# DLRM tower on one core: first block's row numbers from TensorE, a ring of 24 masks, last block folded by tile

## The chip, the core and the metric

One core of a Trainium2 chip. The time is that of one execution on the device in microseconds (us), the median of several. TensorE multiplies, VectorE, ScalarE and GpSimd work on elements, SyncE (SP) issues DMAs; each engine runs its own list of instructions in order and waits on semaphores. TensorE's clock has two levels, 1.2 and 2.4 GHz.

## The reference

For each of 2,048 samples, 26 rows of 128 numbers are taken out of 26 tables and put beside 128 dense features: 27 vectors. All 351 dot products between two of them go, with the dense features (twice), into a tower of three layers.

```python
e = stack([tbl_f[ids[:, f]] for f in range(26)], axis=1)
combined = concatenate([dense[:, None, :], e], axis=1)          # 2048 x 27 x 128
interactions = einsum('bfd,bgd->bfg', combined, combined)
z = concatenate([dense, interactions[:, iu, ju]], axis=1)       # upper triangle, 351
h = concatenate([z, dense], axis=1)                             # 607
h = maximum(h @ W_top1 + b_top1, 0)                             # 512
h = maximum(h @ W_top2 + b_top2, 0)                             # 256
y = h @ W_top3
```

Seventeen tables have 1,250 to 125,000 rows; nine small ones, of 1,000 or 1,250 rows, are the `KEPT` tables.

## The kernel before

The batch is cut into 8 blocks of 256 samples, a block into 2 tiles of 128. All arithmetic is in 32 bits; where TensorE needs its fast format, a number is split into a high and a low part (`_hi`, `_lo`), made by a cast on ScalarE and a subtraction on VectorE.

**Gathered tables.** GpSimd issues one indirect DMA for each tile and each of 17 tables (272 in all) into `rows`, which has room for three tiles. TensorE turns them with `transposes(t, g)` in five groups, and ScalarE and VectorE copy them into `X` (`groups_out`).

**Kept tables.** The nine small tables lie in SBUF, 8 or 10 chunks (rows `chunks * p + c` on partition p) of 125 partitions. A row is selected by a product with a one-hot mask: `select(n, j)` runs for table j of block n, chunk after chunk, two matmuls each (`table_hi`, `table_lo`). A mask says where the sample's id, less `chunks * p`, equals c. These differences are the *row numbers*: a DMA broadcasts the ids of two tables (a *pair* k, 512 ids of 4 bytes) to 125 partitions (`load_ids`), ScalarE's `row_numbers(k)` subtracts `chunks * p` and writes them into a PSUM bank of `ID_BANKS`, and VectorE's `mask(i, c)` compares them with c into `onehot`, a ring of `RING` = 20 masks; i counts tables over all blocks, 9 a block. A mask waits until the one 20 before it is used (`s_used`). `s_hot` counts tables whose masks are all made; a select waits for all masks of its table. In block 0 the last two masks of each table come from ScalarE (`last_masks(j)`, which reads the same broadcast ids).

**Block 0** also loads the tables (`load_raw`, two DMAs a table on SP's queue) and splits them: `split_table(j)` on ScalarE (cast, line 393) and on VectorE (line 537). ScalarE's order in block 0 is, for each j: `split_table(j + 3)`, `select_out(0, j)` (copy of the selected rows into `X`), every second time `row_numbers`, `last_masks(j + 2)`, and from j = 3 on `groups_out(0, j - 3)`; then `row_numbers(6)`, `split_weights`, `groups_out(1, ...)`. SP's order is: ids of tile 0, `shift`, list of pair 0, table 0, other ids, table 1, list of pair 1, dense tile 0, identity, tables 2 to 8 with lists 2 and 3 between them, dense tiles 1 and 2; then, once five tables are split, the weights, then the list of pair 4 and all later ones, each when its buffer (`ID_BUFS` = 4) is free.

**The rest of a block.** `gram` makes the dot products of each sample out of `X` in four units (two a tile) of 128 small matmuls; VectorE's `fold` writes the upper triangle, column after column (26 transposes of 32 x 32 pieces, both tiles at once), into `pairs`; `pair_transposes` turns it for layer 1, whose products stand between the selects of the next block. TensorE's order in block n is: selects 2 to 8 of block n with the transposed pairs and layers 1 and 2 of block n - 1 between them, then the Gram units with layer 3 and selects 0 and 1 of block n + 1 between them. VectorE makes the masks of table 4 in two parts, `AHEAD` = 4 of them before the fold and the others after it.

**The end.** After the last Gram unit: fold, `pair_transposes`, `last_layer1`, `last_layer2`, `layer3`, store.

## Time and profile before

| | us |
|---|---|
| median of 3 runs | 411.98 (411.71 to 412.4) |
| the profiled execution | 408.39 |
| its span, first to last instruction | 406.6 |

TensorE (matmuls) is busy for 347.1 us of the span, VectorE for 300.4, GpSimd for 263.7 and ScalarE for 179.5. The mean granted clock of TensorE over the span is 0.950 of full speed. In the views "PE" is TensorE's matmuls, "PEld" its weight loads, "DVE" VectorE, "ACT" ScalarE, "POOL" GpSimd, and a name with a small q is the engine's issuing queue. Most executions lie within 0.3% of each other; the profiled one is compared with itself and timed runs with timed runs.

### The profile page before, as it was taken

The numbers are of one execution on the slowest core, as the hardware profiler recorded it, in microseconds if no ns is written. First come the engines' busy times: TensorE is split into PE (matmuls) and PEld (weight loads), VectorE is DVE, ScalarE is ACT, GpSimd is POOL, SyncE is SP. The second block draws the span as 40 slices with busy tenths as digits, with TensorE's granted clock in tenths as the row PEclk, the third lists the DMA queues.
The fourth block names the chain that finished last, engine by engine and source line by source line (L and its number), as shares of the span: only waits on it lengthen the run. The fifth ranks groups of instructions, "written<-read, shape, count | busy, mean of one in ns | idle before, by whom it ended". The sixth has DMA issues, their size and how long they took to land.

```text
span 406.6 us, 14441 instructions
## 1 busy us (share of the span) xinstructions
PE 347.1 (85%) x6256; PEld 313.8 (77%) x6256; DVE 300.4 (74%) x908; ACT 179.5 (44%) x298; POOL 263.7 (65%) x276
## 2 busy tenths in 40 slices
PE   0426809889999999999999999999989999999957
PEld 0325808778978898889978997889778997899656
DVE  0646838879968996889878995899679978894251
ACT  3436938624542454244444444145424443344412
POOL 5777777777777777777777777777777777200000
PEclk9965868899999999999999999999999999999978
DMA  7997645324333333233332333243323322100000
GB/s 149 244 239 195 177 139 137 86 55 104 89 88 81 80 84 92 75 80 95 99 89 62 91 92 87 55 104 85 92 81 79 86 54 57 27 2 2 5 2 0
DMA packets 20999, 35.95 MB, mean 88 GB/s; under 512 B 7655, under 2 KB 10351, under 8 KB 20936
## 3 DMA queue, kind: packets, MB, share of 16 engines
q0 software_dynamic: 8704, 17.84, 19.5%
q1 hardware_dynamic: 12232, 17.19, 14.5%
q8 instruction: 49, 0.80, 0.8%
q14 instruction: 14, 0.11, 0.1%
HBM read 35.01 MB, written 0.01 MB: 86 GB/s over the span
## 4 chain that ended last, share of the span: by engine, by line
PE 68%; DVE 14%; DMA 6%; ACT 5%; issue 5%; SPq 2%; ACTq 0%
PE ps L676 16%; PE ps L729 14%; PE ps L677 14%; PE ps L713 12%; PE ps L698 8%; DVE onehot L573 7%; DVE pairs L607 5%; DMA ids_i<-in_ids_kept 4%; DMA raw<-in_tbl 3%; PE ps L763 2%; PE ps L777 1%; ACT ps L350 1%; SPq L282 1%; DVE pairs_T_lo L537 1%; ACT X L346 1%
## 5 line engine op out<-in xcount | busy, mean ns | idle before, releaser
L338 POOL DMA_INDIRECT rows<-in_tbl,idx x272 | 263.5, 969 | 84.9 <-issue 80.5
L573 DVE TENSOR_SCALAR onehot<-ps 125x256 fp32r<-125x256 f32 x590 | 201.2, 414 | 9.9 <-ACT ps L350 8.0
L676 PE MATMUL ps<-onehot,table_hi 125*128 125x256 f32 x608 | 162.5, 302 | 43.3 <-DVE onehot L573 18.7
L676 PEld LDWEIGHTS ps<-onehot,table_hi 125*128 125x128 f32 x608 | 121.0, 199 | 50.9 <-issue 28.3
L677 PE MATMUL ps<-onehot,table_lo 125*128 125x256 f32 x608 | 155.1, 291 | 0.0
L677 PEld LDWEIGHTS ps<-onehot,table_lo 125*128 125x128 f32 x608 | 121.3, 199 | 0.0
L413 ACT COPY X<-ps 128x256 f32<-128x256 f32 x72 | 48.3, 694 | 120.6 <-PE ps L677 68.6
L713 PE MATMUL ps<-X 128*32 128x26 f32 x4096 | 58.1, 195 | 6.6 <-issue 4.3
L713 PEld LDWEIGHTS ps<-X 128*32 128x32 f32 x4096 | 45.7, 111 | 23.3 <-issue 14.2
L534 DVE COPY X<-ps 128x512 f32<-128x512 f32 x28 | 33.5, 1195 | 37.5 <-PE ps L698 37.5
L346 ACT COPY X<-ps 128x384 f32<-128x384 f32 (+1 forms) x52 | 54.5, 1056 | 12.7 <-PE ps L698 11.0
L698 PE MATMUL ps<-ident,rows 128*128 128x128 f32 x288 | 46.2, 283 | 3.1 <-ACT X L346 2.3
L607 DVE STREAM_TRANSPOSE pairs<-ps 128x64 f32<-128x64 f32 x208 | 31.4, 221 | 19.1 <-PE ps L713 18.8
L698 PEld LDWEIGHTS ps<-ident,rows 128*128 128x128 f32 x288 | 32.8, 143 | 5.1 <-issue 3.4
L350 ACT ACTIVATE ps<-ids_i,shift 125x512 f32<-125x512 int32 (+1 forms) x44 | 27.0, 628 | 12.8 <-DMA ids_i<-in_ids_kept 12.8
L537 DVE TENSOR_TENSOR table_lo<-raw,table_hi 125x1024 fp32r<-125x1024 f32 (+1 forms) x9 | 11.6, 1288 | 23.5 <-ACT table_hi L393 23.5
L729 PE MATMUL ps<-pairs_T_hi,w1p_hi 123*128 123x256 f32 (+1 forms) x84 | 23.8, 283 | 0.0
L729 PE MATMUL ps<-pairs_T_lo,w1p_hi 123*128 123x256 f32 (+1 forms) x84 | 23.6, 281 | 0.0
L729 PE MATMUL ps<-pairs_T_hi,w1p_lo 123*128 123x256 f32 (+1 forms) x84 | 23.6, 281 | 0.0
L442 ACT ACTIVATE h_hi<-ps 128x256 fp32r<-128x256 f32 x32 | 12.3, 384 | 23.5 <-PE ps L729 18.5
L450 ACT ACTIVATE h<-ps,b_sb 128x256 f32<-128x256 f32 x16 | 7.6, 474 | 27.3 <-PE ps L729 25.0
L729 PE MATMUL ps<-h_hi,w_hi 128*128 128x256 f32 x56 | 19.2, 343 | 0.0
(54 smaller groups left out, 286.1 us busy)
## 6 DMA issues: line engine op xcount, KB each, us to landing
ids_i<-in_ids_kept SPq DMA_DIRECT2D x36, 250.0 KB
rows<-in_tbl,idx POOLq DMA_INDIRECT x272
raw<-in_tbl SPq DMA_DIRECT2D x7, 448.0 KB
raw<-in_tbl SPq DMA_DIRECT2D x2, 560.0 KB
rows<-in_dense SPq DMA_DIRECT2D x16, 64.0 KB, 3.2
w1d<-in_w SPq DMA_DIRECT2D x2, 256.0 KB, 5.7
w_raw<-in_w SPq DMA_DIRECT2D x1, 512.0 KB, 13.7
w1p<-in_w SPq DMA_DIRECT2D x2, 246.0 KB
```

What stands on the lines that cost most here:

```text
L338: nc.gpsimd.indirect_dma_start(out=rows[:, t % SLOTS, GATHERED.index(col), :], out_offset=None, in_=tables[col - 1], in_offset=bass.Indire ...
L346: return nc.scalar.copy(dst, src)
L350: return nc.scalar.activation(dst, src, func, bias=shift[0:ROWS_P, at_c:at_c + 1])
L413: nc.scalar.copy(X[:, :, 1 + KEPT[j]], selected(j)).then_inc(s_sel_out, 1)
L534: return nc.vector.tensor_copy(dst, src)
L573: made = nc.vector.tensor_scalar(onehot[0:ROWS_P, q % RING, :], ps[0:ROWS_P, ID_BANKS[i // 2 % 2], half], float(c), None, ALU.is_equal)
L607: nc.vector.transpose(pairs[:, :, a:a + 32], src).then_inc(s_fold, 1)
L676: nc.tensor.matmul(selected(j), table_hi[0:ROWS_P, AT[f] + c, :], hot, start=c == 0, stop=False)
L677: nc.tensor.matmul(selected(j), table_lo[0:ROWS_P, AT[f] + c, :], hot, start=False, stop=c == last_c).then_inc(s_used, 1)
L698: last = nc.tensor.transpose(ps[:, TR_BANKS[t % 2][g], j * TILE:(j + 1) * TILE], rows[:, t % SLOTS, GATHERED.index(col), :], ident[:, :])
L713: last = nc.tensor.matmul(ps[32 * s:32 * s + 32, GRAM_BANKS[u], j * COLS:(j + 1) * COLS], X_flat[:, a:a + 32], X[:, b, 0:COLS], start=True ...
L729: last = nc.tensor.matmul(dst, w, x, start=s, stop=e)
```

## The change

Three parts.

**A. Row numbers of block 0.** The five pairs that hold block 0's tables (and the first table of block 1) are no longer broadcast. Ten lists of 256 ids are loaded onto ten partitions beside a row of ones, and TensorE makes the row numbers: `pick` holds, for list i, -`chunks * p` in row 0 and a one in row 1 + i, so one matmul gives id - `chunks * p` on 125 partitions. It does so twice, into `ID_BANKS` for VectorE and into `ID_BANKS_ACT` for ScalarE's `last_masks`. `pick_raw`, `pick_r`, `first_i` and `first_r` lie in slots 1 and 2 of `rows`, so dense tiles 1 and 2 and GpSimd's gathers of tiles 1 and 2 wait until they are read. Later pairs are broadcast as before, with two buffers instead of four.

**B. Ring and waits.** `RING` is 24; `s_hot` counts masks, and a select waits for four masks at a time (`STEP`), then in block 0 for ScalarE's two. All masks of table 4 are made before the fold; those of table 5 are split around `pairs_T_rest`. In later blocks `row_numbers(pair)` stands ahead of `select_out(n, 0)` to `(n, 3)`.

**C. Last block.** `last_fold(t, i)` folds one tile at a time, 26 instructions for each; tile 0's wait for its own two Gram units alone.

```diff
-RING = 20
-AHEAD = 4
-ID_BUFS = 4
+RING = 24
+STEP = 4
+PE_PAIRS = (NS + 1) // 2
+ID_BUFS = 2
-SHIFTS = [(8, 0), (10, 0), (8, 6), (8, 7), (10, 8), (10, 9)]
+SHIFTS = [(8, 0), (10, 0), (0, 6), (0, 7), (0, 8), (0, 9)]
+ID_BANKS_ACT = [5, 6]
...
             sp.dma_start(idx[:, 0, :], ids_v[:, 0]).then_inc(s_idx0, 16)
+            sp.dma_start(pick_raw[:, :, :], pick).then_inc(s_pick, 16)
+            sp.wait_ge(s_ones, 1)
+            sp.dma_start(first_i[1:, :], ids_lists_v[0:FIRST]).then_inc(s_first, 16)
+            load_raw(0)
             sp.dma_start(shift[:, :], shifts).then_inc(s_shift, 16)
-            load_ids(0)
-            load_raw(0)
...
             load_raw(1)
-            load_ids(1)
...
             for i in range(2, NS):
                 load_raw(i)
-                if i < ID_BUFS:
-                    load_ids(i)
+            sp.wait_ge(s_pick_r, 1)
             load_dense(1)
+            for k in range(PE_PAIRS, PE_PAIRS + ID_BUFS):
+                load_ids(k)
...
-            load_dense(2)
...
             sp.dma_start(w2_raw[:, :, :], w2.rearrange("(m p) n -> p m n", p=P)).then_inc(s_w2, 16)
+            sp.wait_ge(s_idp_pe, PE_PAIRS)
+            load_dense(2)
...
+                if t == 1:
+                    pool.wait_ge(s_pick_r, 1)
+                if t == SLOTS - 1:
+                    pool.wait_ge(s_idp_pe, PE_PAIRS)
...
+                act.wait_ge(s_idp_pe, j // 2 + 1)
...
-                    last = shifted(apart[0:ROWS_P, c, :], ids_i[0:ROWS_P, j // 2 % ID_BUFS, half], ACT.Abs,
-                                   chunks, chunks - ACT_CHUNKS + c)
+                    last = shifted(apart[0:ROWS_P, c, :], ps[0:ROWS_P, ID_BANKS_ACT[j // 2 % 2], half], ACT.Abs,
+                                   0, chunks - ACT_CHUNKS + c)
...
-            row_numbers(0)
+            act.wait_ge(s_pick, 16)
+            nc.scalar.copy(pick_r[:, :, :], pick_raw[:, :, :]).then_inc(s_pick_r, 1)
+            act.wait_ge(s_first, 16)
+            nc.scalar.copy(first_r[:, :], first_i[:, :]).then_inc(s_first_r, 1)
             split_table(0)
             last_masks(0)
             split_table(1)
-            row_numbers(1)
...
-                        if j % 2 and j < 8:
-                            row_numbers((j + 3) // 2)
+                        if j == 7:
+                            row_numbers(PE_PAIRS)
...
-                    row_numbers(6)
+                    row_numbers(PE_PAIRS + 1)
...
+                    row_numbers(pair)
                     for j in range(4):
-                        select_out(1, j)
-                else:
-                    if n >= 2:
-                        for j in range(4):
-                            select_out(n, j)
-                    row_numbers(pair)
+                        select_out(n, j)
...
-                    masks(n, 4, AHEAD)
+                    masks(n, 5, 0, 3)
                     pairs_T_rest(n - 1)
-                    masks(n, 5)
+                    masks(n, 5, 3)
...
-                masks(n, NS + 4, 0, AHEAD)
-            for i in range(COLS):
-                fold(BLOCKS - 1, i)
+                masks(n, NS + 4)
+            for t in range(2):
+                for i in range(COLS):
+                    last_fold(t, i)
...
+            def first_row_numbers(k):
+
+                if k >= 2:
+                    pe.wait_ge(s_apart, 2 * k - 2)
+                for bank in (ID_BANKS[k % 2], ID_BANKS_ACT[k % 2]):
+                    for half in range(2):
+                        last = nc.tensor.matmul(ps[0:ROWS_P, bank, half * BLOCK:(half + 1) * BLOCK],
+                                                pick_r[:, 2 * k + half, 0:ROWS_P], first_r[:, :],
+                                                start=True, stop=True)
+                last.then_inc(s_idp_pe, 1)
...
-                    pe.wait_ge(s_hot, i + 1)
-                    if by_act(n, j):
-                        pe.wait_ge(s_hot_act, j + 1)
...
+                    made = CHUNKS[f] - (ACT_CHUNKS if by_act(n) else 0)
+                    if c % STEP == 0 and c < made:
+                        pe.wait_ge(s_hot, hot_number(i, min(c + STEP, made)))
+                        if n == 0 and c == STEP and j % 2 and j // 2 + 2 < PE_PAIRS:
+
+                            first_row_numbers(j // 2 + 2)
+                    if c == made:
+                        pe.wait_ge(s_hot_act, j + 1)
...
+            pe.wait_ge(s_pick_r, 1)
+            pe.wait_ge(s_first_r, 1)
+            for k in range(2):
+                first_row_numbers(k)
```

The new fold of the last block:

```python
def last_fold(t, i):

    n, f = BLOCKS - 1, FOLDS[i]
    if i == 0:
        dve.wait_ge(s_gram, UNITS * n + 2 * t + 2)
        if t == 0:
            dve.wait_ge(s_pt, NK * n)
    if f not in (COLS - 1, SPLIT - 1):
        dve.wait_ge(s_fold, COLS * (n + t) + FOLDS.index(f + 1) + 1)
    src = ps[:, GRAM_BANKS[2 * t]:GRAM_BANKS[2 * t] + 2, 0:UNIT * COLS].rearrange(
        "p u (q f) -> p u q f", f=COLS)[:, :, :, f]
    a = fold_column(f)
    nc.vector.transpose(pairs[:, t, a:a + 32], src).then_inc(s_fold, 1)
```

## Rows read from the trace of the kernel before

**Rows 1.** Page: TensorE's busy time, and a DMA group with us to landing.

```profile
PE 347.1 (85%) x6256; PEld 313.8 (77%) x6256; DVE 300.4 (74%) x908; ACT 179.5 (44%) x298; POOL 263.7 (65%) x276
...
w_raw<-in_w SPq DMA_DIRECT2D x1, 512.0 KB, 13.7
```

**Rows 2.** Stretches by time, one block: length, busy per engine, clock, DMA share, GB/s.

```profile
117.30:160.60 43.30, 42.02 (x783) 37.86 (x783) 36.60 (x114) 18.59 (x33) 32.73 (x35) 1.00 0.32 81
```

**Rows 3.** Stretches by time, two early ones (PE, PEld, DVE, ACT, POOL, clock).

```profile
20.00:30.00 10.00, 3.28 (x16) 3.08 (x15) 4.40 (x8) 3.26 (x5) 7.56 (x9) 0.67 1.04 241
46.00:58.00 12.00, 4.29 (x35) 3.84 (x33) 5.55 (x10) 5.44 (x8) 9.56 (x9) 0.82 0.49 146
```

**Rows 4.** The chain in order of time, 20 to 92 us: start, us, what.

```profile
31.37 0.21 PE ps L677
...
42.90 15.45 DMA ids_i<-in_ids_kept
```

**Rows 5.** ScalarE's timeline, block 0: start, duration, instruction, [idle before <-releaser].

```profile
13.19 1.05 ACT L393 CAST table_hi<-raw 125x1024 fp32r<-125x1024 f32 x1 [1.82 <-DMA raw<-in_tbl]
...
34.43 1.05 ACT L393 CAST table_hi<-raw 125x1024 fp32r<-125x1024 f32 x1 [3.71 <-DMA raw<-in_tbl]
...
35.81 0.71 ACT L350 ACTIVATE ps<-ids_i,shift 125x512 f32<-125x512 int32 x1
36.45 0.89 ACT L350 ACTIVATE apart<-ids_i,shift 125x256 f32<-125x256 int32 x2
...
37.91 1.03 ACT L393 CAST table_hi<-raw 125x1024 fp32r<-125x1024 f32 x1
...
50.80 0.67 ACT L413 COPY X<-ps 128x256 f32<-128x256 f32 x1
58.37 0.87 ACT L350 ACTIVATE ps<-ids_i,shift 125x256 f32<-125x256 int32 x2 [6.90 <-DMA ids_i<-in_ids_kept]
...
67.60 0.67 ACT L413 COPY X<-ps 128x256 f32<-128x256 f32 x1 [0.68 <-PE ps L677]
```

**Rows 6.** GpSimd's timeline, its last gather.

```profile
347.94 0.94 POOL L338 DMA_INDIRECT rows<-in_tbl,idx  x1 [0.30 <-issue]
```

**Rows 7.** DMA view, 136.8 to 138.3 us, while one list moves: share of 16 engines.

```profile
q1 hardware_dynamic: 89, 0.18, 33.0%
```

**Rows 8.** VectorE's timeline, block 0: a table's low part and its six masks.

```profile
28.86 1.23 DVE L537 TENSOR_TENSOR table_lo<-raw,table_hi 125x1024 fp32r<-125x1024 f32 x1 [4.01 <-ACT table_hi L393]
30.01 2.07 DVE L573 TENSOR_SCALAR onehot<-ps 125x256 fp32r<-125x256 f32 x6
```

**Rows 9.** TensorE's timeline, block 3: layer 1's last product, the next select's first.

```profile
186.39 0.28 PE L729 MATMUL ps<-pairs_T_lo,w1p_hi 106*128 106x256 f32 x1
186.51 0.29 PE L676 MATMUL ps<-onehot,table_hi 125*128 125x256 f32 x1
```

**Rows 10.** SP's queue, the first weight's issue and w2's.

```profile
36.76 0.33 SPq L302 DMA_DIRECT2D w1d<-in_w  x1
...
42.39 0.40 SPq L307 DMA_DIRECT2D w_raw<-in_w  x1
```

**Rows 11.** Waits over the span: total us, times, longest.

```profile
PE ps L676 <- DVE onehot L573: 18.7, 15, 13.2
```

**Rows 12.** VectorE's timeline around the fold of a middle block.

```profile
173.78 3.95 DVE L607 STREAM_TRANSPOSE pairs<-ps 128x64 f32<-128x64 f32 x26 [1.82 <-PE ps L713]
177.65 1.38 DVE L573 TENSOR_SCALAR onehot<-ps 125x256 fp32r<-125x256 f32 x4
```

**Rows 13.** Timeline of the end, from the last transposes of gathered rows on.

```profile
381.38 0.55 PE L698 MATMUL ps<-ident,rows 128*128 128x128 f32 x3
...
388.93 3.95 DVE L607 STREAM_TRANSPOSE pairs<-ps 128x64 f32<-128x64 f32 x26 [4.33 <-PE ps L713]
...
392.93 1.64 PE L723 MATMUL ps<-ident,pairs 128*123 128x128 f32 x6 [3.17 <-DVE pairs L607]
...
394.22 2.91 PE L777 MATMUL ps<-pairs_T_hi,w1p_hi 123*128 123x256 f32 x12
```

More of the change, by code:

```diff
@@ L85, with dlrm_kernel @@
     FOLDS += [f for f in (COLS - 1 - i, SPLIT - 1 - i) if f >= (SPLIT if f == COLS - 1 - i else 0)]
-def dlrm_kernel(nc, dense, ids, ids_kept, tables, w1, b1, w2, b2, w3, identity, shifts, out):
+def dlrm_kernel(nc, dense, ids, ids_kept, tables, w1, b1, w2, b2, w3, identity, pick, shifts, out):
     fp32, f32r, i32 = mybir.dt.float32, mybir.dt.float32r, mybir.dt.int32
@@ L94, in dlrm_kernel @@
     ids_v = ids.rearrange("(t p) f -> p t f", p=TILE)
[L95 removed]
+    ids_pairs_v = ids_kept.rearrange("(k c) -> k c", c=2 * BLOCK)
+    ids_lists_v = ids_kept.rearrange("(i c) -> i c", c=BLOCK)
     out_v = out.rearrange("(n b) o -> n o b", b=BLOCK)
@@ L117, in dlrm_kernel @@
         idx = sb("idx", [P, TILES, FEATS - 1], i32)
+        rows_at = room[0]
         rows = sb("rows", [P, SLOTS, NL, DIM])
@@ L177, in dlrm_kernel @@
         s_shift = sem("s_shift")
+        s_ones = sem("s_ones")
+        s_first = sem("s_first")
+        s_pick = sem("s_pick")
+        s_pick_r = sem("s_pick_r")
+        s_first_r = sem("s_first_r")
+        s_idp_pe = sem("s_idp_pe")
         s_ident = sem("s_ident")
@@ L352, in row_numbers @@
             def row_numbers(k):
-                act.wait_ge(s_ids[k % ID_BUFS], 16 * (k // ID_BUFS + 1))
-                if k == 0:
-                    act.wait_ge(s_shift, 16)
-                if k >= 2:
-                    act.wait_ge(s_hot, 2 * k - 2)
+                act.wait_ge(s_ids[k % ID_BUFS], 16 * ((k - PE_PAIRS) // ID_BUFS + 1))
+                act.wait_ge(s_hot, hot_number(2 * k - 2, 0))
                 c0, c1 = (CHUNKS[KEPT[i % NS]] for i in (2 * k, 2 * k + 1))
@@ L560, in split_weights @@
                 dve.sem_inc(s_fixed, 1)
-            def last_chunk(i):
-                return CHUNKS[KEPT[i % NS]] - 1 - (ACT_CHUNKS if by_act(i // NS, i % NS) else 0)
             def mask(i, c):
                 if c == 0 and i % 2 == 0:
-                    dve.wait_ge(s_idp, i // 2 + 1)
+                    if i // 2 < PE_PAIRS:
+                        dve.wait_ge(s_idp_pe, i // 2 + 1)
+                    else:
+                        dve.wait_ge(s_idp, i // 2 + 1 - PE_PAIRS)
                 q = chunk_number(i, c)
@@ L572, in mask @@
                 half = slice((i % 2) * BLOCK, (i % 2 + 1) * BLOCK)
-                made = nc.vector.tensor_scalar(onehot[0:ROWS_P, q % RING, :], ps[0:ROWS_P, ID_BANKS[i // 2 % 2], half],
-                                               float(c), None, ALU.is_equal)
-                if c == last_chunk(i):
-                    made.then_inc(s_hot, 1)
+                nc.vector.tensor_scalar(onehot[0:ROWS_P, q % RING, :], ps[0:ROWS_P, ID_BANKS[i // 2 % 2], half],
+                                        float(c), None, ALU.is_equal).then_inc(s_hot, 1)
             def masks(n, j, c0=0, c1=None):
@@ L580, in masks @@
                 if n < BLOCKS:
-                    for c in range(last_chunk(n * NS + j) + 1)[c0:c1]:
+                    for c in range(CHUNKS[KEPT[j]] - (ACT_CHUNKS if by_act(n) else 0))[c0:c1]:
                         mask(n * NS + j, c)
@@ L607, in fold @@
                 nc.vector.transpose(pairs[:, :, a:a + 32], src).then_inc(s_fold, 1)
+            def last_fold(t, i):
+                n, f = BLOCKS - 1, FOLDS[i]
+                if i == 0:
+                    dve.wait_ge(s_gram, UNITS * n + 2 * t + 2)
+                    if t == 0:
+                        dve.wait_ge(s_pt, NK * n)
+                if f not in (COLS - 1, SPLIT - 1):
+                    dve.wait_ge(s_fold, COLS * (n + t) + FOLDS.index(f + 1) + 1)
+                src = ps[:, GRAM_BANKS[2 * t]:GRAM_BANKS[2 * t] + 2, 0:UNIT * COLS].rearrange(
+                    "p u (q f) -> p u q f", f=COLS)[:, :, :, f]
+                a = fold_column(f)
+                nc.vector.transpose(pairs[:, t, a:a + 32], src).then_inc(s_fold, 1)
             def pairs_T_rest(n):
@@ L905, in columns @@
         return dram(name, _np.asarray(a).reshape(-1, P).T)
-    shifts = -_np.array([[chunks * p + c for chunks, c in SHIFTS] for p in range(P)], _np.float32)
+    shifts = -_np.array([[step * p + c for step, c in SHIFTS] for p in range(P)], _np.float32)
+    first = 2 * PE_PAIRS
+    pick = _np.zeros((1 + first, first, P), _np.float32)
+    for i in range(first):
+        pick[0, i] = -CHUNKS[KEPT[i % NS]] * _np.arange(P)
+        pick[1 + i, i] = 1.0
     ids = _np.asarray(inputs["ids"])
@@ L914 @@
         dram("w2", inputs["W_top2"]), columns("b2", inputs["b_top2"]), columns("w3", inputs["W_top3"]),
-        dram("identity", _np.eye(P, dtype=_np.float32)), dram("shifts", shifts), out)
+        dram("identity", _np.eye(P, dtype=_np.float32)), dram("pick", pick), dram("shifts", shifts), out)
     r = _run(nc, [arrays], core_ids=[0])
```

27 lines of the change are left out of this document (17 added, 10 removed).

## The prediction, made before the changed kernel was run

> **What bounds the kernel now.** I read the page first, then the stretches by time, the chain, ScalarE's timeline and the waits. TensorE is busy 85% of the span [rows 1], but unevenly: in a block in the middle (117.3 to 160.6 us) it is busy 42.02 of 43.30 us at full clock [rows 2], and at the start 3.28 of 10 us (20 to 30) and 4.29 of 12 us (46 to 58), with a mean granted clock of 0.67 and 0.82 [rows 3]. So the middle offers at most 1.3 us a block, and the first 68 us hold the big loss. The chain of work has one DMA on it for 15.45 us: an `ids_i` list, from its issue at 42.90 [rows 4]. ScalarE's timeline shows the same from the other side [rows 5]: `select_out(0, 5)` begins at 50.80, the next instruction, `row_numbers(4)`, at 58.37 after 6.90 us of waiting for the list, and the masks that table 7 needs stand behind it. Before that ScalarE waited for tables: its `table_hi` casts of tables 1 to 4 run from 13.19 to 34.43, 7.1 us apart, the last after 3.71 us of waiting for the landing.
>
> **Part A: row numbers out of TensorE.** Removed: five list broadcasts of 250 KB (four went between the tables, the fifth is the one above) and five `row_numbers` of ScalarE. Added: a `pick` load of 56 KB and ten lists of 1 KB, two casts on ScalarE, 20 matmuls, and a wait of ScalarE on `s_idp_pe` for each table.
>
> *When tables land.* Tables 2, 3 and 4 each had a list beside them, 7.1 us a table. Table 5 had none: its cast at 37.91 waited for nothing, so it landed at most 3.48 us after table 4 [rows 5]. The DMA engines moved 241 GB/s in that stretch [rows 3]; a gather of 64 KB every 1.24 us [rows 6] takes 52 of it, so the 512 KB of a table need at least 2.7 us. A list costs far more than its bytes: 250 KB at 241 GB/s are 1.0 us. The reason is in the rows too: while one list moves, its queue holds 33% of the 16 engines [rows 7], about five of them, and a table is complete only when these five are through. Without lists I take 2.9 us a table, between 2.7 and 3.48. Table 1 landed at 13.19 behind one list and one table and should at about 11; table 4 is then there at 20. The other bound is that only the lists' bytes go: 1.0 MB, 4.2 us, table 4 at 30.2. I take 20, because the row of table 5 lies near it and contradicts the other. The Trainium skill has the mechanism (DMA: Bandwidth & Descriptors, "Why a DMA increments its semaphore by 16 and not by 1"): a transfer runs on the largest number of engines up to 16 that divides its outer dimension, which is five for 125 rows. By that rule table 4 lands near 20, by bytes alone near 30; the trace's 33% agrees with the rule.
>
> *What then sets the pace.* From `last_masks(3)` at 36.45 ScalarE goes on, with no wait for a table, to `select_out(0, 8)` at 67.60: 31.15 us [rows 5]. Out of these go the wait of 6.90 and two `row_numbers` of 0.87: 22.5 are left. `last_masks(3)` begins 2.02 us after table 4 lands, 0.71 of it `row_numbers(2)`: 1.3 from now on, at 21.3. But VectorE needs 1.23 + 2.07 = 3.3 us a table [rows 8], more than 2.9, and TensorE, which sends matmuls 0.21 us apart in this stretch [rows 4] against 0.12 at full clock [rows 9], needs 3.4 us for the 16 of a table, besides transposes and the new row-number matmuls (four every second table). I add 2 us for both: 23.3. `select_out(0, 8)` is then at 45.8 instead of 67.60: **21.8 us less**. The two new casts have 1,280 and 256 columns; a cast of 1,024 takes 1.05 us [rows 5], so they take 1.6. They lie ahead of table 0, where ScalarE waits anyway; with that cover gone they would cost their 1.6.
>
> *What is late next.* `split_weights` stands behind `row_numbers(6)`. The first weight is issued once table 4's low part exists (36.76 now) and w2 landed 13.7 us after its issue at 42.39 [rows 1, 10], at 56.1, that is 19.3 us after the first issue. New: the first issue at about 24, w2 at 43 to 50. ScalarE wants it about 3 us after 45.8. Behind it stand the copies `groups_out(1, ...)`, for which TensorE waits. I charge 1.5 us, with bounds of 0 and 7 (the landing at 56.1 as today). On SP, dense tile 2 now waits for TensorE's fifth row numbers, and the lists of pairs 7 and 8 for `row_numbers(5)` and `(6)`; dense tile 3 is queued behind them and is wanted a block later. Pair 7 is asked for near 43 and wanted at the start of block 1, some 12 us later. I charge nothing; behind late weights it could be 3. GpSimd's new wait ahead of tile 2 comes after 34 gathers of 1.24 us [rows 6], at about 46, after TensorE's fifth row numbers (in the select of table 5, some 15 us before the stage's end).
>
> **Part B: ring and waits.** TensorE's selects waited 18.7 us for VectorE's masks, in 15 waits, 13.2 of it the very first [rows 11]; the other 14, two in each of seven blocks, make 5.5 us. They follow the fold: VectorE waits 1.82 us for the Gram products, folds for 3.95, and only then makes the last four masks of table 4, in 1.38 [rows 12]. With 24 slots these four fit into the 1.82 us, so the select of table 4 waits for nothing; that of table 5 may start after four masks instead of eight. Bounds: 0 if another wait takes their place (ScalarE's copies of the transposed pairs, say), 9.0 if all of TensorE's 1.28 idle us of a block went [rows 2]. I take **5.5**, the waits that the edit names. The eleven more waits a block on TensorE cost nothing where they are already true: a select with true waits follows layer 1 at the usual 0.12 us [rows 9]. `row_numbers(pair)` moves ahead of four copies, into the time in which ScalarE waits for the Gram products.
>
> **Part C: last block.** The 26 folds take 3.95 us, with TensorE idle for 3.17 of it [rows 13]. Tile 0's 26 half-size folds now run beside the last Gram products; tile 1's stay on the path. At today's pace per instruction nothing is gained, at half of it 1.9 us; an instruction this short is mostly fixed cost, so **0.5**. After the idle time TensorE needs 2.91 us for 12 products, twice the 0.12 us of rows 9. If 0.5 us less idle time kept the clock up, some 2 us more would go; I don't count on it.
>
> **Sum.** -21.8 + 1.5 - 5.5 - 0.5 = -26.3 us. The profiled execution took 408.39 us (span 406.6 and 1.8 around it), so it should take about 382; the median of the timed runs is 411.98, which gives **386**.
>
> **Rivals.** *Tables stay slow* (chance 0.2): they land earlier by the bytes alone, table 4 at 30.2. Then `last_masks(3)` is at 31.5 and `select_out(0, 8)` at 54.0: -13.6, nothing for the weights, sum -19.6: 392. For it: a DMA share of 1.04 [rows 3] is a full pipe. Against it: the 3.48. *The weights take the stall's place* (0.12): ScalarE is held by w2 until it lands as today, 5.5 us over my 1.5, and the list of pair 7 adds up to 3: 391 to 394. For it: the 512 KB of w2 took 13.7 us [rows 1], far below 241 GB/s. *Gathers become the bound* (0.03): the last is issued at 347.94 [rows 6] and there by 351; the last transposes, at 381.38 [rows 13], would be at 355. It decides only beyond a gain of 30: 382. *Slower* (0.03): all 590 masks now raise `s_hot`, where one in eight did. VectorE has 6.7 us idle in a block [rows 2] and 76 masks; to eat that and the 3.8 us a block that I expect to win (26.3 / 7), the signal has to cost (6.7 + 3.8) / 76 = 0.14 us. From there on it ends above 412; at 0.2 us it adds 7 x 76 x 0.06 = 32. Against it: folds carry a signal each and follow one another by 3.95 / 26 = 0.15 us in all [rows 12]. That the edit doesn't act can be left out: the waits that it removes are on the chain.
>
> **How the numbers follow.** My forecast, 381 to 391, has 0.62: down to 381 with Part B near its bound or the clock kept at the end. Up to 397 go the two slower-than-forecast rivals with half of Part B missing. So 381 to 397 leaves out less than 2 in 10. About 0.2% is what a measurement of this kernel can tell from no change. Faster 0.95 (all cases but the last rival, and some room for an error of mine), same 0.02, slower 0.03.
>
> **What would show it.** Right: `table_hi` casts about 3 us apart; no `ids_i` DMA on the chain before 60 us; the first Gram products near 47; a block of 42.5 instead of 43.3 us; folding in two stretches at the end, the second of about 3.4 us. Wrong: casts still 6 us or more apart; ScalarE waiting for `w_raw` or `ids_i` ahead of `groups_out(1, 0)`; masks more than 0.35 us apart; TensorE waiting for gathered rows.

## The result and the profile after

The changed kernel takes **377.44 us** (376.43 to 378.02, four executions) beside 411.85 of the kernel before: ratio 0.9172 [0.9131, 0.9213]. The forecast was 386 (381 to 397): the direction is right and the gain, 34.4 us, is larger than the 26.3 of the sum. Three more comparisons of the same kernel gave 377.89, 379.66 and 380.37, so its gain lies between 30.1 and 34.4 us. A median is of all executions, a ratio of the faster ones of each kernel, those within 1.5% of its fastest. The profiled execution took 376.43 us, its span is 374.6, 32.0 us less than before.

Layer 3 of a block ends the work on it, so the starts of layer 3 divide both spans:

| stretch | before | after | difference | forecast |
|---|---|---|---|---|
| start to the first Gram products | 68.32 | 42.20 | -26.1 | -21.8 |
| on to the first layer 3 (120.74, 97.83) | 52.42 | 55.63 | +3.2 | +0.7 |
| six blocks, to the seventh layer 3 (381.93, 353.71) | 261.19 | 255.88 | -5.3 | -4.7 |
| on to the last layer 3 (403.56, 371.59) | 21.63 | 17.88 | -3.75 | -0.5 |
| sum | | | -32.0 | -26.3 |

(The +0.7 is 1.5 for what is late next less Part B's 0.8 of one block.)

The page of the changed kernel, against [rows 1]: TensorE is now busy for 91% of the span.

```profile
PE 342.4 (91%) x6276; PEld 310.2 (83%) x6276; DVE 302.3 (81%) x935; ACT 177.5 (47%) x293; POOL 262.6 (70%) x276
...
w_raw<-in_w SPq DMA_DIRECT2D x1, 512.0 KB, 13.6
```

Its stretches by time, for [rows 3] and [rows 2] (length; PE, PEld, DVE, ACT, POOL busy; granted clock; DMA share; GB/s):

```profile
20.00:30.00 10.00, 9.04 (x67) 8.12 (x68) 10.00 (x24) 9.90 (x17) 8.00 (x7) 1.00 1.03 249
...
48.00:56.00 8.00, 4.64 (x81) 3.97 (x82) 5.65 (x13) 6.36 (x8) 6.17 (x7) 0.70 0.34 97
117.00:160.00 43.00, 42.02 (x792) 38.54 (x791) 37.51 (x118) 19.62 (x33) 32.64 (x35) 1.00 0.33 83
```

From 20 to 30 us TensorE is busy 9.04 us instead of 3.28, VectorE and ScalarE have no time left, and the granted clock is 1.00 (its level of 2.4 GHz). The DMA engines move 249 GB/s beside 241: the same bytes per second, but now tables.

ScalarE's timeline after, for [rows 5]:

```profile
13.88 1.04 ACT L421 CAST table_hi<-raw 125x1024 fp32r<-125x1024 f32 x1 [0.34 <-DMA raw<-in_tbl]
16.67 1.05 ACT L421 CAST table_hi<-raw 125x1024 fp32r<-125x1024 f32 x1 [1.75 <-DMA raw<-in_tbl]
...
19.74 1.03 ACT L421 CAST table_hi<-raw 125x1024 fp32r<-125x1024 f32 x1
20.67 0.66 ACT L441 COPY X<-ps 128x256 f32<-128x256 f32 x1
21.10 0.82 ACT L381 ACTIVATE apart<-ps,shift 125x256 f32<-125x256 f32 x2
...
41.40 0.75 ACT L441 COPY X<-ps 128x256 f32<-128x256 f32 x1
41.90 0.73 ACT L381 ACTIVATE ps<-ids_i,shift 125x512 f32<-125x512 int32 x1
45.09 0.62 ACT L426 CAST w1s_hi<-w1d 128x512 fp32r<-128x512 f32 x1 [2.46 <-DVE w1d L573]
46.59 1.66 ACT L430 CAST w1p_hi<-w1p 123x512 fp32r<-123x512 f32 x3 [0.89 <-DMA w1p<-in_b]
```

Casts follow at 2.8 us a table. Table 4's at 19.74 waits for nothing, `last_masks(3)` is at 21.10, `select_out(0, 8)` at 41.40, and between 19 and 43 us no instruction of ScalarE waits. Then comes what is late next: 2.46 us for the sum `w1d`, which VectorE makes only after 24 masks, and 0.89 for the rows of `w1p`. For w2, which the prediction charged, nothing waits: its cast at 48.16 follows at once.

TensorE's timeline of that place, and the end of the chain of work that leads to it:

```profile
50.42 0.52 PE L755 MATMUL ps<-ident,rows 128*128 128x128 f32 x3 [2.99 <-ACT X L377]
...
53.92 0.90 PE L755 MATMUL ps<-ident,rows 128*128 128x128 f32 x3 [0.82 <-DMA rows<-in_tbl,idx]
```

```profile
47.56 1.20 POOL rows L369
48.76 0.30 issue
49.06 4.82 DMA rows<-in_tbl,idx
```

The chain runs through GpSimd's 34 gathers of tiles 0 and 1 from the very start: the last begins at 49.06 and its rows are there at 53.9. After the wait of 2.99 us TensorE is slower too: from 51.4 to 57.9 us it is at half pace, its matmuls of 256 columns 0.21 us apart instead of 0.12, and the granted clock of 48 to 56 us reads 0.70.

TensorE's wait for masks fell from 18.7 us in 15 waits [rows 11] to this:

```profile
PE ps L733 <- DVE onehot L600: 4.0, 2, 3.2
```

The end, for [rows 13]:

```profile
356.28 6.85 DVE L646 STREAM_TRANSPOSE pairs<-ps 128x32 f32<-128x32 f32 x52
...
363.18 0.92 PE L781 MATMUL ps<-ident,pairs 128*123 128x128 f32 x6 [2.72 <-DVE pairs L646]
364.12 1.68 PE L835 MATMUL ps<-pairs_T_hi,w1p_hi 123*128 123x256 f32 x12
371.59 1.06 PE L821 MATMUL ps<-h,w_sb 128*1 128x256 f32 x4
```

TensorE waits 2.72 us instead of 3.17, and then its transposes take 0.92 instead of 1.64 and twelve products 1.68 instead of 2.91: its pace did not fall to half during the fold. The pause of 1.25 us in the last Gram products of the kernel before (387.18 to 388.42, put down to nothing that the profile shows) was 0.16 us.

### The profile page after: what moved, and what is told of

Same layout as the page of the kernel before. It is cut to its first block, busy times and chain, and to the rows that moved or that the text cites. A ratio compares the mean times of both kernels' runs of the same rounds, so it can differ in the third digit from the quotient of the medians.

```text
span 374.6 us, 14497 instructions
## 1 busy us (share of the span) xinstructions
PE 342.4 (91%) x6276; PEld 310.2 (83%) x6276; DVE 302.3 (81%) x935; ACT 177.5 (47%) x293; POOL 262.6 (70%) x276
## 4 chain that ended last, share of the span: by engine, by line
PE 74%; POOL 10%; DVE 7%; issue 5%; ACT 2%; DMA 2%; ACTq 0%; POOLq 0%
PE ps L787 17%; PE ps L733 16%; PE ps L734 15%; PE ps L770 12%; POOL rows L369 10%; PE ps L755 8%; DVE pairs L632 5%; PE ps L821 2%; PE ps L781 2%; DVE pairs L646 2%; DMA rows<-in_tbl,idx 1%; PE ps L835 1%; ACT X L377 1%; PE ps L851 1%; ACT ps L381 1%
## 5 line engine op out<-in xcount | busy, mean ns | idle before, releaser
L733 PE MATMUL ps<-onehot,table_hi 125*128 125x256 f32 x608 | 158.7, 297 | 6.7 <-DVE onehot L600 4.0
L734 PE MATMUL ps<-onehot,table_lo 125*128 125x256 f32 x608 | 152.2, 287 | 0.0
L733 PEld LDWEIGHTS ps<-onehot,table_hi 125*128 125x128 f32 x608 | 118.1, 194 | 14.1 <-issue 12.0
L734 PEld LDWEIGHTS ps<-onehot,table_lo 125*128 125x128 f32 x608 | 118.4, 195 | 0.0
L632 DVE STREAM_TRANSPOSE pairs<-ps 128x64 f32<-128x64 f32 x182 | 27.4, 222 | 7.9 <-PE ps L770 7.6
L381 ACT ACTIVATE ps<-ids_i,shift 125x512 f32<-125x512 int32 (+1 forms) x37 | 23.0, 632 | 14.4 <-DVE onehot L600 14.4
## 6 DMA issues: line engine op xcount, KB each, us to landing
w1d<-in_w SPq DMA_DIRECT2D x2, 256.0 KB, 10.9
```

The costliest lines, as they stand in the source:

```text
L381: return nc.scalar.activation(dst, src, func, bias=shift[0:ROWS_P, at_c:at_c + 1])
L632: nc.vector.transpose(pairs[:, :, a:a + 32], src).then_inc(s_fold, 1)
L733: nc.tensor.matmul(selected(j), table_hi[0:ROWS_P, AT[f] + c, :], hot, start=c == 0, stop=False)
L734: nc.tensor.matmul(selected(j), table_lo[0:ROWS_P, AT[f] + c, :], hot, start=False, stop=c == last_c).then_inc(s_used, 1)
```

## The experiments

Below, *pace* is the distance of TensorE's matmuls of 256 columns: 0.21 us at half, 0.12 at full. "Last segment" is the time from the seventh to the eighth layer 3. Kernels named together shared the runs of the kernel before.

### The lists and the tables

`lists125` is the changed kernel plus four useless broadcasts of 250 KB beside tables 0 to 3; `lists128` the same to 128 partitions. Nothing reads them for the result.

```diff
+                sp.dma_start(extra[k % 3][0:125, :],
+                             ids_pairs_v[k:k + 1, :].broadcast_to([125, 2 * BLOCK])).then_inc(s_extra[k % 3], 16)
```

> The changed kernel with four broadcasts of no use put back where the lists 0 to 3 stood, 512 ids to 125 partitions each, 250 KB. Nobody reads them. Theory 1, five engines: tables 2 to 4 come about 7 us apart again instead of 3, table 4 at about 32 us, and the kernel is 10 to 14 us slower than the changed one: 387 to 391. Theory 2, bytes: 1.0 us more a table, hidden in part behind VectorE's 3.1 us a table: 378 to 381.

> The same four broadcasts to 128 partitions instead of 125, 256 KB each. Theory 1, five engines: 128 rows spread over all 16 engines, so this costs what its bytes cost, 1.0 us a table, mostly hidden: 378 to 381. Theory 2, any broadcast of this kind is slow, whatever its number of rows: 387 to 391, like the one to 125.

Measured: 389.15 us, ratio 0.949 [0.9439, 0.954], and 382.3, 0.9307 [0.926, 0.9354], beside 377.4 to 380.4 of the changed kernel. ScalarE's casts of tables 1 to 4, first with 125, then with 128 partitions:

```profile
13.26 1.04 ACT L434 CAST table_hi<-raw 125x1024 fp32r<-125x1024 f32 x1 [1.65 <-DMA raw<-in_tbl]
...
34.05 1.04 ACT L434 CAST table_hi<-raw 125x1024 fp32r<-125x1024 f32 x1 [3.50 <-DMA raw<-in_tbl]
```

```profile
12.80 1.04 ACT L434 CAST table_hi<-raw 125x1024 fp32r<-125x1024 f32 x1 [1.62 <-DMA raw<-in_tbl]
...
23.99 1.04 ACT L434 CAST table_hi<-raw 125x1024 fp32r<-125x1024 f32 x1 [1.03 <-DMA raw<-in_tbl]
```

6.93 us a table with 125 partitions, 3.73 with 128, though the lists of the second hold 2% more bytes. A list costs 4.1 us over a table alone (2.8) when it has 125 rows and 0.9 when it has 128; the latter is near its bytes (256 KB at 250 GB/s). So the number of partitions decides the cost and not the bytes, and Part A's first step is shown. (`lists128`, expected at 378 to 381, came out a little above.) By the rule that the prediction cites from the Trainium skill (DMA: Bandwidth & Descriptors, "Why a DMA increments its semaphore by 16 and not by 1"), 125 rows go to five engines and 128 to sixteen; both runs agree.

`list4_early` is the kernel before with the list of pair 4 in a buffer of its own, loaded behind table 4, ahead of the weights.

```diff
+                if i == 4:
+                    sp.dma_start(list4[0:ROWS_P, :],
+                                 ids_kept_v[4:5, :].broadcast_to([ROWS_P, 2 * BLOCK])).then_inc(s_list4, 16)
```

> The kernel before with one edit: list 4 has a buffer of its own and is loaded behind table 4, ahead of the weights. All broadcasts stay. Theory 1: ScalarE's wait of 6.90 us for the list goes, tables 5 to 8 come some 3 us later because of the list, and the gain is 4 to 7 us, far below the 22 us of part A, because tables 2 to 4 still come 7 us apart. Theory 2, the one late list was most of it: a gain of 12 us or more, as its 15.45 us on the chain suggest.

405.44 beside 412.58, 0.9845 [0.9797, 0.9894]: 7.1 us less, first Gram products at 62.47, though the wait that it removes was the 15.45 us piece of the chain [rows 4]. Table 5 comes later for it, 5.2 us after table 4 (casts at 33.05 and 38.23) instead of 3.5. So the single late list was worth some 7 us (the interval allows 4.4 to 8.4), the lists between the tables the rest.

### Part B

`no_b` is the changed kernel with 20 slots, the old order on VectorE and ScalarE, and one wait for all masks of a table; `ring20` keeps the waits in steps of four and ScalarE's order.

```diff
-RING = 24
+RING = 20
...
-                    masks(n, 5, 0, 3)
+                    masks(n, 4, 4)
                     pairs_T_rest(n - 1)
-                    masks(n, 5, 3)
+                    masks(n, 5)
...
-                    if c % STEP == 0 and c < made:
-                        pe.wait_ge(s_hot, hot_number(i, min(c + STEP, made)))
+                    if c == 0:
+                        pe.wait_ge(s_hot, hot_number(i, made))
...
```

> The changed kernel without part B: ring of 20, a select waits for all masks of its table, the orders of before on VectorE and ScalarE; masks still raise the semaphore one by one. Theory: the two waits a block come back, 0.88 us a block in the profiled executions, 6 us in seven blocks: about 383.5, a layer-3 period of 43.5 us instead of 42.65. Rival: part B works mostly in block 0, where selects start two masks earlier: the period stays at 42.7 and block 0 takes 3 us or more longer.

> The changed kernel with a ring of 20 masks and VectorE's old order (four masks of table 4 behind the fold), but with waits in steps of four and row_numbers ahead of the copies. Theory: the four masks behind the fold are late for the select of table 4 no more, since they are its second step; 0.4 us a block at most comes back: 377.5 to 380. Rival: the ring is what gives the gain, and nearly all 6 us come back.

`no_b`: 385.38, 0.9395 [0.9346, 0.9444], some 2 us above the 383.5 expected. `ring20`: 378.42, 0.9213 [0.9169, 0.9257], no different from the changed kernel. The period of a block is 43.7 us in `no_b` and 42.65 in the first profile of the changed kernel, so B is worth 1.05 us in each of six periods. The four profiles of the changed kernel alone spread from 255.2 to 258.8 us for the six, but all profiles bear it out: 254.2 to 258.8 us in the thirteen with steps of four, 256.0 in the mean, and 261.2 to 262.7 in the seven without, 262.1 in the mean. In `ring20` they took 255.75: the steps of four with the order on ScalarE give nearly all of it, and the ring gives nothing that can be measured. The two were not tried apart. In block 0, `no_b` showed more. Its stretch from 20 to 30 us:

```profile
20.00:30.00 10.00, 9.41 (x41) 8.99 (x42) 9.43 (x22) 7.72 (x14) 7.88 (x7) 0.50 1.02 253
```

Granted clock 0.50 (1.2 GHz), 41 matmuls instead of 67, ScalarE waiting 1.99 us for TensorE, first Gram products at 45.42: what the prediction's extra 2 us meant. TensorE had idled 2.10 us ahead of the select at 20.59 there. But that Part B averts this is not shown. In the other three profiles of the changed kernel (`after_again`, `after_third`, `after_fourth`, below) the pace was at half from 10 us to 22.1, 22.9 and 21.8, and the first Gram products came at 44.89, 44.24 and 44.43, within 1.2 us of `no_b`; in the first profile the pace was full from 13.7 us on. `after_third` from 10 to 20 us:

```profile
10.00:20.00 10.00, 9.05 (x38) 8.37 (x39) 8.97 (x20) 4.58 (x7) 8.07 (x7) 1.00 1.03 266
```

The column of the granted clock reads 1.00 there and the matmuls are 0.21 us apart, so the pace is read from their distance below.

To test that the clock is the cause, `no_b_warm` and `no_b_warm125` add useless matmuls ahead of block 0's selects.

```diff
                     for j in range(NS):
+                        if 1 <= j < 4:
+                            for i in range(10):
+                                nc.tensor.matmul(ps[:, 7, 0:BLOCK], table_hi[0:ROWS_P, 0, :], table_hi[0:ROWS_P, 0:2, :],
+                                                 start=True, stop=True)
                         select(0, j)
```

`no_b_warm` has them from j = 0 on, with the operands `pick_r` and `first_r` of 11 partitions.

> The changed kernel without part B, with ten matmuls of no use (256 columns, into a free bank) ahead of each of block 0's first four selects, where TensorE waits for masks. Theory 1, the clock: without part B the granted clock was 0.50 from 20 to 30 us, and the first Gram product came at 45.42 instead of 42.20; if TensorE is busy instead of idle ahead of these selects, the clock stays at 1.00 there and the first Gram product comes back to 42 to 43.5. Theory 2, the masks: part B brings block 0 forward because selects start two masks earlier, whatever the clock: 45 us or more, later still by the added matmuls.

> The changed kernel without part B, with ten matmuls of no use ahead of block 0's selects 1, 2 and 3, this time with operands on 125 partitions instead of 11 (both from table 0's high part, 256 columns). With 11 partitions TensorE was busy without a gap from 20 to 40 us and its matmuls stayed 0.21 us apart until 40.5. Theory 1: busy time alone does not bring the pace of 0.12 us, but full operands do: 0.12 from about 17 us on, the first Gram product at 43 to 45. Theory 2: the pace does not depend on what the added matmuls hold: 0.21 until 35 us or more again, the first Gram product after 48.

The first gave 390.98 and missed both expectations, Theory 2 by coming later still; five of its six executions took 389.3 to 391.8 us and one 384.76, and the ratio, 0.9443 [0.9352, 0.9534], is that of the two fastest. The second gave 385.11, 0.9372 [0.9304, 0.944], beside `no_b`'s 385.38. Their stretches, first with 11 partitions, then with 125:

```profile
30.00:40.00 10.00, 10.00 (x45) 9.32 (x45) 5.30 (x12) 5.26 (x8) 7.56 (x9) 1.00 0.73 211
```

```profile
20.00:30.00 10.00, 9.07 (x73) 8.62 (x73) 9.44 (x22) 9.87 (x20) 7.87 (x8) 1.00 1.05 249
```

With full-height operands the pace was 0.12 from 16.6 us on, 73 matmuls in the ten microseconds, first Gram products at 44.03, in the range expected. With 11 partitions TensorE was busy all the time from 20 to 40 us and its matmuls, the selects' too, stayed 0.21 us apart until 39.8; the first Gram products came at 52.35. That the 11 partitions are the cause is not shown: each is one profile, the changed kernel itself went to full pace at 13.7 us in one execution and at 22.9 in another, and the two edits differ in one more thing, the ten matmuls ahead of the first select. Yet the 1.4 us that the pace gained in block 0 did not reach the end: the first layer 3 is at 98.20, at 97.63 in `no_b`. Something else holds it. So the pace explains when the first Gram products come, not the total.

### What holds block 0's end

`spread` cuts each load of `w1p` into 96 rows and the rest; `spread_order` also makes the sum `w1d` ahead of the last masks. `direct_rows` replaces the last seven gathers of tile 1 by plain loads of dense features, so that part isn't the reference's. `after_again` is the changed kernel once more.

```diff
-                sp.dma_start(w1p[0:n, k, :], w1[P + row:P + row + n, :]).then_inc(s_w, 16)
+                for p0, p1 in ((0, 96), (96, n)):
+                    sp.dma_start(w1p[p0:p1, k, :], w1[P + row + p0:P + row + p1, :]).then_inc(s_w, 16)
```
```diff
+            for g in (3, 4):
+                for col in GROUPS[g]:
+                    sp.dma_start(rows[:, 1, GATHERED.index(col), :], dense_v[1]).then_inc(s_direct[g - 3], 16)
```

> The changed kernel once more, beside the runs of this call. The kernel before spread from 408.4 to 415 us in 18 executions, and its profiled one, 408.39, was the lowest of them. Theory: the changed kernel keeps TensorE's clock up in block 0 and spreads less, 376 to 379, and its median stands 33 to 36 us below that of before. Rival: it spreads as widely (376 to 383), and its median is 379 or more.

> The changed kernel with the three weight loads of layer 1's pair rows (123, 123 and 105 rows) cut into 96 rows and the rest. Theory 1: the 123-row loads run on three engines, fill their queues until about 46.5 us, and tile 1's last gathered rows, issued by 48.76, land behind them only at 53.92; cut, w1p is there by 42, ScalarE does not wait for it (0.89 us now), the rows land by 51.5, and the kernel is 1 to 2.5 us faster. Rival: GpSimd's own issue rate decides, nothing changes by more than 0.5 us.

> As spread, and VectorE adds the two dense parts of w1 right behind the masks of block 1's table 0 instead of behind those of its table 1. Theory: ScalarE's wait of 2.46 us for this sum goes, its copies of tile 1's groups begin at 46 instead of 49.11, TensorE's wait of 2.99 us for them goes, and the kernel is 2 to 4 us faster than the changed one, 374 to 375.5, unless tile 1's gathered rows (last issue at 48.76) set the pace: then it equals spread.

> The changed kernel in which tile 1's last seven gathers (groups 3 and 4) are direct loads of dense rows by SyncE, early; these seven tables' rows of tile 1 are therefore not the reference's. GpSimd has 265 gathers instead of 272. Theory 1, tile 1's gathered rows hold block 0's end: the last transposes of tile 1 start at 51 to 52 instead of 53.92, and the first layer 3 comes 1.5 to 3 us earlier than 97.8. Theory 2, ScalarE's weights and copies hold it: 97 to 98, no change.

| kernel | first Gram | tile 1's last transposes | first layer 3 | median, ratio |
|---|---|---|---|---|
| changed | 42.20 | 53.92 | 97.83 | 377.44, 0.9172 [0.9131, 0.9213] |
| `after_again` | 44.89 | | 96.97 | 377.89, 0.9241 [0.9191, 0.929] |
| `spread` | 41.81 | 52.27 | 96.77 | 378.22, 0.9222 [0.9164, 0.9281] |
| `spread_order` | 44.10 | | 96.61 | 381.27, 0.9309 [0.9264, 0.9355] |
| `direct_rows` | 42.07 | 53.33 | 96.20 | 378.09, 0.9221 [0.915, 0.9292] |

The first Gram products vary by 3 us between these: in the two kernels at 44 and more the pace was at half until 22 us, in the others until 13.7 to 15.3. The first layer 3 varies by 1.6 without following them. So the selects of block 0 no longer set the end of that stage; the gathers of tile 1, the split weights and ScalarE's copies seem to lie within 1 or 2 us of each other, and no run takes all three away. With seven gathers gone, the last transposes start only 0.6 us earlier, since TensorE still waits 3.10 for ScalarE's copy ahead of them; the first layer 3 comes 1.6 earlier, as its Theory 1 said. None of the three edits is clearly faster in the median, though `spread` was expected to gain 1 to 2.5 us and `spread_order` 2 to 4. Why `spread_order` is some 3 us slower isn't settled: its profile is of its fastest execution, 378.58, and shows no wait for `w1d`.

### Part C and the clock at the end

`c_only` is the kernel before with Part C alone, `no_c` the changed kernel with the old fold. `warm_end` is the kernel before with 24 useless matmuls during the last fold.

```diff
-            for i in range(COLS):
-                fold(BLOCKS - 1, i)
+            for t in range(2):
+                for i in range(COLS):
+                    last_fold(t, i)
```

> The kernel before with part C alone (last block folded tile by tile). Theory 1, the idle time and the clock: the fold on the path gets only 0.3 to 0.5 us shorter (3.94 to about 3.55 us), and the rest of what the end gained (3.8 us in the profiled executions) is TensorE's clock, which stays up in some executions and not in others; a gain between 0.4 and 3 us, with the six transposes after the fold at 0.92 us where it stays up and at 1.64 where it falls. Theory 2, the fold itself: the gain is 3 us or more in every execution, whatever the clock.

> The changed kernel without part C (both tiles folded at once, as before). Theory 1: the end goes back to an idle time of about 3.2 us on TensorE, the clock falls there, and the kernel is 2.5 to 3.5 us slower than the changed one (about 380 us). Theory 2, the gain at the end came with parts A and B: 0.4 us slower only (about 378 us).

> The kernel before with 24 matmuls of no use (256 columns, into a free half of a bank) on TensorE ahead of the last block's pair transposes, while VectorE folds. Their result isn't read. Theory 1: TensorE is busy instead of idle for about 2.9 us, the clock stays up, the transposes take 0.92 us instead of 1.64 and layer 1's first twelve products 1.7 instead of 2.9: 2 to 2.5 us faster than before. Theory 2: no difference, or 0.1 us slower.

`c_only`: 412.08 beside 412.58, 1.0002 [0.9967, 1.0038], no difference, where 0.4 to 3 us were expected. `no_c`: 379.52, 0.9209 [0.9163, 0.9255], between the medians of the changed kernel (377.44 to 380.37), so taking Part C away costs nothing that these runs can tell. `warm_end`: 411.13, 1.5 us below instead of 2 to 2.5, and 0.9895 [0.9835, 0.9956] by the three fastest of its six; its transposes took 0.66 us and its 36 products 4.54, where the kernel before took 1.64 and 6.07. Its 24 useless matmuls ran at half pace at first, took 4.56 us and ended 1.0 us behind the fold, so that from the start of the fold to the last layer 3 it won 1.3 us only (13.29 instead of 14.63). The ends of `c_only` and of `warm_end`, from the chain of each:

```profile
393.43 1.64 PE ps L738 x6
395.07 5.66 PE ps L792 x36
```

```profile
399.30 0.66 PE ps L723 x6
399.98 4.54 PE ps L777 x36
```

So splitting the fold gains little by itself, about 0.45 us of TensorE's wait; the gain in the first profile is the kept pace, and in `c_only` it wasn't kept. Nor is it in each execution of the changed kernel. `end_warm` is to make sure of it with 14 useless matmuls ahead of the last dense products; `after_third` and `after_fourth` are the changed kernel unchanged, beside it.

```diff
+            for i in range(14):
+                nc.tensor.matmul(ps[:, 3, BLOCK:2 * BLOCK], w1s_hi[:, 0:P], dense_T_hi[:, :], start=True, stop=True)
```

> The changed kernel with 14 matmuls of no use (128 partitions, 256 columns) on TensorE while VectorE folds the last tile. Theory: the pace stays at 0.12 us after the fold in every execution, layer 1's 36 products take 4.54 us; the changed kernel has this by itself in some executions only (17.9 us from the last but one layer 3 to the last in two profiles, 19.3 to 20.4 in variants). So 0.5 to 2 us faster than the changed kernel on the same chip. Rival: no difference, because the clock does not fall there in the changed kernel.

> The changed kernel, as control for the three runs beside it: 376 to 380, ratio to before 0.917 to 0.925.

> The changed kernel with 14 useless full-size matmuls ahead of the last dense products, once more and timed in more rounds, since its first timing (377.05 beside 379.66 of the changed kernel) had intervals that overlap. In the profiles so far the last segment (last layer 3 but one to the last) took 17.9 us where TensorE's pace held after the last fold (twice) and 19.3 to 20.7 where it was halved. Theory: the changed kernel holds the pace after the fold in some executions and loses it in others, the useless matmuls make it hold each time: 1 to 2.5 us less in the median than the changed kernel, less spread, last segment 18.2, the 36 products after the fold 0.12 us apart from the first. Rival: the difference of 2.6 was scatter: medians within 0.5 us.

> The changed kernel unchanged, as the other half of that comparison. Theory: median 377.5 to 380, wider spread than beside it; if the profiled execution lost the pace, a last segment of 19.5 to 20.8 and the first of the 36 products 0.21 us apart. Rival: within 0.5 us of the kernel beside it.

| kernel | median | ratio | last segment in the profile |
|---|---|---|---|
| `end_warm` | 377.05 | 0.9171 [0.9101, 0.9241] | 18.19 |
| `after_third` | 379.66 | 0.9225 [0.915, 0.9301] | 20.73 |
| `end_warm_again` | 376.39 | 0.9201 [0.9151, 0.9251] | 18.42 |
| `after_fourth` | 380.37 | 0.9276 [0.9227, 0.9325] | 20.45 |

The ends of `after_fourth` and of `end_warm_again`:

```profile
364.39 1.64 PE L781 MATMUL ps<-ident,pairs 128*123 128x128 f32 x6 [2.69 <-DVE pairs L646]
365.69 2.91 PE L835 MATMUL ps<-pairs_T_hi,w1p_hi 123*128 123x256 f32 x12
```

```profile
362.65 0.92 PE L781 MATMUL ps<-ident,pairs 128*123 128x128 f32 x6 [1.05 <-DVE pairs L646]
363.59 1.69 PE L835 MATMUL ps<-pairs_T_hi,w1p_hi 123*128 123x256 f32 x12
```

`after_fourth` waited as long for the fold (2.69 us) as the first profile of the changed kernel (2.72), and lost the pace that the other kept. Where the pace held through, the last segment is 17.88 and 17.89 us; where it was lost, 20.45 and 20.73. From the first of the six transposes to the last layer 3 that is 8.41 us (twice) against 10.66 and 10.38; the rest is the pause in the last Gram products, 0.16 and 0.20 against 0.53 and 1.06. Kernels with the same end lie in between too: `spread`, `spread_order` and `direct_rows` were at half pace for part of the way and took 9.5 to 9.9 us.

With the useless matmuls the pace held both times (8.40 us), which is 2.0 and 2.3 us less than beside them. The medians are 2.6 and 4.0 us below, more than the two expectations (0.5 to 2, 1 to 2.5); in the second, larger comparison the executions overlap only by one (375.67 to 378.94 against 378.33 to 381.11). Not all of that is the end: in the profiles the six blocks, which the edit doesn't touch, are 3.0 and 2.3 us shorter as well. `end_warm_again` has the lowest median of the study, 376.39.

## Why the prediction was right or wrong

- *Where the loss was* was read rightly: the first 68 us gave most of the gain, the blocks in the middle about a microsecond each.
- *Part A, when tables land*: right. Table 4 was forecast for 20 and its cast at 19.74 waits for nothing; `lists125` and `lists128` show the reason. The rival "tables stay slow" falls.
- *Part A, the 2 us added for VectorE and TensorE at low clock*: a step that failed in this execution. `last_masks(3)` came at 21.10 (21.3 without the addition), and the rest to `select_out(0, 8)` took 20.3 us instead of 22.5, since ScalarE waited for nobody. TensorE's pace was taken from a trace in which it starved; fed, it ran at full pace from 13.7 us on. In the three later profiles of the same kernel it was at half until about 22 us and the first Gram products came 2.0 to 2.7 us later, so that with them the gain of this stage is 23.4 to 24.1 us, and the charge of 2 us was no bad one. It costs less in the total than its size: by the table above, the first layer 3 doesn't follow the selects over the last 3 us.
- *What is late next*: failed in its cause and its size. 1.5 us were charged for w2, for which nobody waited. Against Part A's 26.1 and B's share of a block, 4.0 us (3.2 + 0.8) came back, 3.5 of it before tile 1's last transposes: through `w1d`, `w1p`, the copies and the gathers of tile 1, in shares that no run separates. The prediction has the gathers as a bound only at the end, where they are never waited for; they are already a bound at tile 1. It put the end of 34 gathers at about 46 us, by 1.24 us each, the distance of the last ones. In this stretch two begin 1.40 us apart in the mean, the 34th begins at 49.06, and its rows land at 53.9. The first two stages together were forecast at -21.1 and measured at -22.9: two misses of 4.3 and 2.5 us with opposite signs, and that they nearly cancel is luck. The dense tile, the lists of pairs 7 and 8 and GpSimd's new waits cost nothing, as charged.
- *Part B*: right in size, 4.7 forecast and 5.3 measured in six periods (6.3 by `no_b`, 6.1 between the means of all profiles), but it is the steps of four and the order, not the ring as the prediction argued: with 20 slots the select no longer needs all masks of table 4 at once. That the eleven more waits and the 590 signals cost nothing is right (masks 0.336 us apart), and the rival "slower" falls.
- *Part C*: the step that failed most for its size. The fold's own term, 0.5, is right: the half-size folds take 3.48 us a tile, and TensorE waits 0.45 less. "I don't count on it" was said of the clock, which was so put at nothing, and it was most of the gain: 2.2 of the 3.75 us. Another 1.1 is the pause of TensorE's instructions that was 1.25 us before and 0.16 after, which the prediction doesn't have. Both are luck of the profiled execution: in the four profiles of the changed kernel the pace gives 2.2 us twice and about nothing twice, and the pause is 0.16 to 1.06 us.
- *From the profiled execution to the median*: wrong by about 2.6 us. The sum was added to a median 3.6 us above the profiled execution; the changed kernel's median lies 1.0 above its own. The kernel before spread from 406 to 416 us in nearly all its executions here, and its profiled one, 408.39, was among the fastest. The 0.3% given ahead for most executions, and the prediction's 0.2%, are too small: the intervals of the ratios here are 0.4 to 0.9% to either side.

Of the 8.6 us missed, 1.8 lie before the first layer 3, 0.6 in the blocks, 3.25 at the end and some 2.9 in the last point, rounding included. So four steps failed: the one from the profiled execution to the median (2.6 us), the clock at the end (put at nothing, 2.2 us), the charge for what is late next (1.5 instead of 4.0) and, in this execution, the 2 us of Part A. What decides whether the kernel before runs in 406 or 416 us stays open, and so does what decides whether TensorE keeps its pace: of the kernel before only one execution was profiled.

## What to carry to other kernels

Price a starved engine's instructions at the pace it will have when it is fed, and give the lower pace a case of its own: here the same kernel had either, from one execution to another. Two profiles are too few to tell such a term from chance. After a large stall is removed, list everything that becomes ready within the next few microseconds (gathers, weight sums, copies), because the first finish of the old bound stops mattering there. A short dependent tail after a fold is worth a few useless full-size matmuls: 14 of them, 1.9 us of an idle TensorE, kept the pace in two profiles of two, worth 2.0 and 2.3 us there. Too many cost what they gain: 24 outlasted the fold by 1.0 us.

## What the runs showed of the hardware

- A broadcast of 250 KB to 125 partitions delayed the table beside it by 4.1 us, one of 256 KB to 128 partitions by 0.9.
- TensorE busy for 10.00 of 10 us with matmuls of 11-partition operands among its selects kept a pace of 0.21 us throughout in the one profile taken, and the profile's granted clock reads 1.00 in that stretch, as it does for `after_third` from 10 to 20 us: the distance between matmuls of one shape tells the level, the column did not. With matmuls of 125-partition operands ahead of the same selects but the first, the pace was 0.12 from 16.6 us on.
- Block 0 of one kernel, in four profiles: the pace went from 0.21 to 0.12 us at 13.7, 21.8, 22.1 and 22.9 us, and the first Gram products came at 42.20 in the first and at 44.2 to 44.9 in the others.
- After a wait of 2.7 us for the last fold, TensorE ran at full pace in two profiles of the changed kernel and at half pace in two others of the same kernel, and from its first instruction after the wait to the last layer 3 it took 8.41 us (twice), or 10.66 and 10.38.
- A fold instruction of 128 x 32 took 0.134 us (26 in 3.48), one of 128 x 64 took 0.152 (26 in 3.95): half the size saved an eighth.
- GpSimd's gathers began 1.24 us apart from 330 to 348 us of the kernel before, and 1.40 in the mean over the first 34 of the changed kernel.
